# Position rows first, third tile embedded behind the second, second tile's copy amid the first norm, bias in ten rows

## What was changed

The load of the position rows moves to the front of its DMA queue. The first load of the marks takes four tiles' columns where it took two. The bias comes in as 10 rows of 128 where it was 128 rows of 10, and the store of its parts is issued ahead of the third tile's patches. On VectorE the halving of a patch tile is cut in two; the high half of tile 2 goes between the variance and the shift of tile 0, the rest behind. On TensorE tile 2 is embedded straight behind tile 1 (its low half of patches is waited for only ahead of the last six matmuls), tile 3 takes its old place, and three filler matmuls follow the turning of tile 1. On ScalarE `copy_h` loses the squares, which become `squares_a`, and the copies of tiles 1 and 2 move ahead.

```diff
--- before.py
+++ after.py
@@ -176,8 +176,8 @@
         wtok_s = sb("wtok_s", [P, TKC, D])
         base_s = sb("base_s", [3 * BASE, D + 2])
         wqkv_s = sb("wqkv_s", [P, KC, 3 * D])
-        braw, brest = sb("braw", [P, BIASES // P]), sb("brest", [P, BIASES // P])
-        bpart = sb("bpart", [P, len(PARTS), BIASES // P], BF16)
+        braw, brest = sb("braw", [BIASES // P, P]), sb("brest", [BIASES // P, P])
+        bpart = sb("bpart", [BIASES // P, len(PARTS), P], BF16)
         bias_s = sb("bias_s", [BP, BIASES], BF16)
         wo_s = sb("wo_s", [P, KC, D])
         wfc_s = sb("wfc_s", [P, KC, MLP])
@@ -438,20 +438,20 @@
             third = lambda c: slice(c * CHUNK, (c + 1) * CHUNK)
             half = TKC // 2
             marks = sel.bitcast(BF16)
+            sp.dma_start(base_s[:], base).then_inc(w_in["tok"], 16)
             sp.dma_start(wtok_s[:, third(0), :], wtok[:, third(0), :]).then_inc(first_in[0], 16)
             sp.dma_start(patch_s[0][:, third(1), :], patches[0, :, third(1), :]).then_inc(first_in[1], 16)
             sp.dma_start(wtok_s[:, third(2), :], wtok[:, third(2), :]).then_inc(first_in[2], 16)
-            sp.dma_start(base_s[:], base).then_inc(w_in["tok"], 16)
-            sp.dma_start(sel16[:, 0:2 * P], marks[:, 0:2 * P]).then_inc(marks_in[0], 16)
+            sp.dma_start(sel16[:, 0:4 * P], marks[:, 0:4 * P]).then_inc(marks_in[0], 16)
             sp.dma_start(patch_s[1][:, 0:half, :], patches[1, :, 0:half, :]).then_inc(patch_in[1], 16)
+            sp.wait_ge(bias_made, 5)
+            sp.dma_start(parts.rearrange("n (p j) -> p n j", j=P), bpart[:]).then_inc(bias_out, 16)
             sp.dma_start(raw_patch[2], patches[2]).then_inc(raw_in[2], 16)
-            sp.wait_ge(bias_made, 5)
-            sp.dma_start(parts.rearrange("n (p j) -> p n j", p=P), bpart[:]).then_inc(bias_out, 16)
             sp.wait_ge(ones_made, 2)
             sp.wait_ge(bias_out, 16)
             for n, q in enumerate(PARTS):
                 sp.dma_start(bias_s[q:q + 1, :], parts[n:n + 1, :]).then_inc(bias_in, 16)
-            sp.dma_start(sel16[:, 2 * P:TP], marks[:, 2 * P:TP]).then_inc(marks_in[1], 16)
+            sp.dma_start(sel16[:, 4 * P:TP], marks[:, 4 * P:TP]).then_inc(marks_in[1], 16)
 
             def load_gu(s, e):
                 for h in range(2):
@@ -715,6 +715,8 @@
                 act.activation(h_all[:, s.n, :], ps_tok(s.n)[:, 0:D], ACT.Copy,
                                scale=1 / (SPLIT * PSPLIT) if s.n in SPLIT_TILES else 1.0,
                                accum_out=total[:, 0, s.n:s.n + 1]).then_inc(h_copied, 1)
+
+            def squares_a(s):
                 act.wait_ge(h_copied, s.times(1, 1))
                 squares(0, s.n, h_all[:, s.n, :], a_stats)
 
@@ -813,20 +815,24 @@
 
             halve_tok()
             copy_h(Step(0, 0))
+            squares_a(Step(0, 0))
             act.wait_ge(w_in["consts"], 32)
             act.activation(col2[:], colc[:, COL_LN2W:COL_LN2W + 2 * KC], ACT.Copy, scale=XSPLIT).then_inc(col2_made, 1)
             norm_a(Step(0, 0))
+            copy_h(Step(0, 1))
             scale_xh(Step(0, 0))
+            squares_a(Step(0, 1))
             turn_xn(Step(0, 0))
-            copy_h(Step(0, 1))
+            copy_h(Step(0, 2))
+            squares_a(Step(0, 2))
             negate_qk(Step(0, 0))
             exp_qk(Step(0, 0))
             copy_v(Step(0, 0))
             norm_a(Step(0, 1))
             scale_xh(Step(0, 1))
-            copy_h(Step(0, 2))
             turn_xn(Step(0, 1))
             copy_h(Step(0, 3))
+            squares_a(Step(0, 3))
 
             def gelu_shared(j):
                 act.wait_ge(sgu_done, j + 1)
@@ -875,6 +881,7 @@
                     act.wait_ge(col2_made, 1)
                 for n in soon:
                     copy_h(Step(0, n))
+                    squares_a(Step(0, n))
                 if t + 2 < TILES:
                     norm_a(s.off(2))
                     scale_xh(s.off(2))
@@ -1057,10 +1065,13 @@
                     ve.scalar_tensor_tensor(wtok16[1][:, part, :], wtok_s[:, part, :], SPLIT, wtok16[0][:, part, :],
                                             ALU.mult, ALU.subtract).then_inc(toklo_made, 1)
 
-            def halve_patch(t):
+            def high_of_patch(t):
 
                 ve.wait_ge(raw_in[t], 16)
                 ve.tensor_scalar(patch16[t][0], raw_patch[t], PSPLIT, None, ALU.mult).then_inc(phi_made, 1)
+
+            def rest_of_patch(t):
+
                 ve.wait_ge(phi_made, t - 1)
                 ve.scalar_tensor_tensor(patch16[t][1], raw_patch[t], PSPLIT, patch16[t][0], ALU.mult, ALU.subtract).then_inc(plo_made, 1)
 
@@ -1070,6 +1081,8 @@
                 squares = spread[:, 0, 0:1]
                 ve.wait_ge(a_stats, 1)
                 ve.tensor_scalar(one(tmp, 0), squares, 1 / D, EPS, ALU.mult, ALU.add).then_inc(var_made, 1)
+
+                high_of_patch(2)
                 ve.wait_ge(root_made, 1)
                 ve.scalar_tensor_tensor(one(tmp, 4), one(rstd, 0), one(rstd, 0), squares, ALU.mult, ALU.mult).then_inc(v_passed, 1)
                 ve.tensor_tensor(one(shift, 0), one(rstd, 0), less[:, 0, 0:1], ALU.mult).then_inc(a_shift, 1)
@@ -1077,9 +1090,10 @@
                 ve.tensor_scalar(one(tmp, 5), one(tmp, 4), 1 / D, EPS, ALU.mult, ALU.add).then_inc(var_made, 1)
 
             rest_of_tok()
-            halve_patch(2)
             first_shift()
-            halve_patch(3)
+            rest_of_patch(2)
+            high_of_patch(3)
+            rest_of_patch(3)
             for k in range(KC):
                 part = slice(k * MLP, (k + 1) * MLP)
                 ve.wait_ge(fc_in[k], 16)
@@ -1519,17 +1533,20 @@
                 else:
                     pe.wait_ge(h_copied, t - 1 if t < TILES - 1 else t)
                 if t == 2:
+                    pe.wait_ge(toklo_made, 3)
+                if t == 4:
                     pe.wait_ge(marks_in[1], 16)
-                    pe.wait_ge(toklo_made, 3)
                 pe.matmul(ps_tok(t)[:, 0:D], sel16[:, t * P:(t + 1) * P], base16, start=True, stop=False)
                 if t in SPLIT_TILES:
-                    pe.wait_ge(plo_made, t - 1)
+                    pe.wait_ge(phi_made, t - 1)
                     products = [(patch16[t][b][:, k, :], wtok16[a][:, k, :]) for b, a in ((0, 0), (0, 1), (1, 0)) for k in range(TKC)]
                 else:
                     if t >= 4:
                         pe.wait_ge(late_in[s.par], 16 * ((t - 2) // 2))
                     products = [(patch_s[s.par][:, k, :], wtok_s[:, k, :]) for k in range(TKC)]
                 for n, (x, w) in enumerate(products):
+                    if t in SPLIT_TILES and n == 2 * TKC:
+                        pe.wait_ge(plo_made, t - 1)
                     last = pe.matmul(ps_tok(t)[:, 0:D], x, w, start=False, stop=(n == len(products) - 1))
                 last.then_inc(tok_done, 1)
 
@@ -1689,6 +1706,7 @@
             keep_busy(WARM)
             embed_first()
             embed(1)
+            embed(2)
             pe.wait_ge(w_in["consts"], 32)
             turn_xh(Step(0, 0))
             keep_busy(3)
@@ -1697,9 +1715,9 @@
             pe.wait_ge(xnT_made, 1)
             project_qk(Step(0, 0))
             project_v(Step(0, 0))
-            embed(2)
+            embed(3)
             turn_xh(Step(0, 1))
-            embed(3)
+            keep_busy(3)
 
             def turn(t, soon=(), late_on=()):
 
@@ -2002,7 +2020,7 @@
     ws = [f["L0_attn_%s_w" % n] for n in "qkv"]
     bs = [f["L0_attn_%s_b" % n] for n in "qkv"]
     a["wqkv"] = chunks(np.concatenate(ws))
-    a["bias"] = np.concatenate(bs + [f["L0_attn_o_b"], f["L0_attn_proj_b"]]).reshape(P, -1)
+    a["bias"] = np.concatenate(bs + [f["L0_attn_o_b"], f["L0_attn_proj_b"]]).reshape(-1, P)
     a["wo"] = chunks(f["L0_attn_o_w"])
     a["wfc"] = chunks(f["L0_attn_fc_w"])
     a["wproj"] = chunks(f["L0_attn_proj_w"])
```

## The computation

```python
h = patches(x) @ tok_W.T + tok_b            # 36 patches of each of 32 images, and a class token
h = concat([class_token, h]) + pos_embedding # 1184 tokens of 256
h = h + attn_block(layernorm(h))             # inside: layernorm * w + b, q/k/v, elu + 1,
                                             # 16 heads mixed per token, o, layernorm, MLP
h = h + moe(layernorm(h))                    # 16 experts, each takes its 148 best tokens, + shared MLP
```

## Where the time went without the edit

| what | before |
|---|---|
| time, median of 3 (lowest, highest) | 441.36 us (440.52, 444.35) |
| the profiled execution: its time, its span | 443.61 us, 441.7 us |
| busy share: TensorE, VectorE, ScalarE, GpSimd | 94%, 79%, 65%, 45% |
| TensorE busy in the first three slices of 11 us, in tenths | 6, 7, 9 |
| granted clock of TensorE there, in tenths | 9, 8, 9 |
| HBM traffic over the span | 157 GB/s |

### Profiler output for the unedited kernel

The page is one execution under the profiler, slowest core; times in us unless marked ns, Lnnn a source line. Parts: engine busy times, 40 slices in busy tenths (PEclk is TensorE's granted clock), DMA queues, the critical chain, the costliest instruction groups (busy, mean ns, idle before and its releaser), DMA issues. The chain is left out here.

```text
span 441.7 us, 11110 instructions
## 1 busy us (share of the span) xinstructions
PE 414.1 (94%) x4168; PEld 368.6 (83%) x4168; DVE 350.0 (79%) x550; ACT 285.8 (65%) x682; POOL 199.6 (45%) x238
## 2 busy tenths in 40 slices
PE   6799999999999998997999999999999999999980
PEld 3477888888988886886778799999999999999970
DVE  2799999899999998326997587888887888888830
ACT  2465576987897774866541066677667777777740
POOL 1237555776458025321350424555554555555322
PEclk9899999999999998999999999999999999999996
DMA  8802492000000000005302388888998999997411
GB/s 283 315 21 71 142 328 120 14 0 13 13 13 1 13 13 0 15 26 201 105 1 96 102 266 310 304 306 307 296 303 285 319 321 328 333 339 250 112 22 15
DMA packets 21055, 69.82 MB, mean 158 GB/s; under 512 B 4666, under 2 KB 11812, under 8 KB 14620
## 3 DMA queue, kind: packets, MB, share of 16 engines
q1 hardware_dynamic: 14828, 60.92, 39.4%
q0 software_dynamic: 4608, 5.41, 6.3%
q10 hardware_dynamic: 1584, 3.03, 1.8%
HBM read 64.02 MB, written 5.33 MB: 157 GB/s over the span
## 5 line engine op out<-in xcount | busy, mean ns | idle before, releaser
L629 POOL DMA_INDIRECT xg<-token_rows,slot_g x32 | 41.9, 1309 | 71.6 <-DVE slot_g L1406 46.4
L640 POOL DMA_INDIRECT out_rows<-scratch,slot_s x32 | 50.4, 1574 | 37.0 <-ACT scratch L989 30.0
L1900 PE MATMUL bank<-scratch,wfc_s 128*128 128x148 f16 x512 | 52.6, 227 | 1.1 <-DVE scratch L1305 1.1
L1900 PE MATMUL bank<-scratch,wsh_s 128*128 128x148 f16 x512 | 52.6, 227 | 0.0
L958 ACT ACTIVATE scratch<-bank 128x296 f32<-128x296 f32 x64 | 26.5, 414 | 40.3 <-PE bank L1900 37.6
L1900 PE MATMUL bank<-scratch,wproj_s 128*128 128x148 f16 x256 | 50.6, 227 | 0.0
L1255 DVE SCALAR_TENSOR_TENSOR wproj_s<-wex_s,wfc_s 128x1024 f16<-128x1024 f32 x32 | 39.1, 1226 | 12.5 <-ACT wfc_s L847 9.7
L1925 PE MATMUL bank<-scratch,wex_s 128*128 128x148 f32 x312 | 48.3, 297 | 0.2
L1900 PEld LDWEIGHTS bank<-scratch,wfc_s 128*128 128x128 f16 x512 | 42.0, 98 | 1.7 <-issue 1.2
L1900 PEld LDWEIGHTS bank<-scratch,wsh_s 128*128 128x128 f16 x512 | 42.1, 98 | 0.5
L1925 PEld LDWEIGHTS bank<-scratch,wex_s 128*128 128x128 f32 x312 | 41.2, 190 | 1.3 <-issue 0.5
(11 more groups left out here) (233 smaller groups left out, 1038.4 us busy)
## 6 DMA issues: line engine op xcount, KB each, us to landing
wex_s<-in_wex SPq DMA_DIRECT2D x48, 1024.0 KB, 5.4
patch_s<-in_patches SPq DMA_DIRECT2D x6, 384.0 KB, 3.1
token_rows<-y_s SPq DMA_DIRECT2D x10, 128.0 KB, 1.7
out_rows<-h_all SPq DMA_DIRECT2D x5, 256.0 KB
wex_s<-in_wfc ACTq DMA_DIRECT2D x2, 512.0 KB, 9.7
wproj_s<-in_wproj SPq DMA_DIRECT2D x1, 1024.0 KB, 8.0
wex_s<-in_wsh SPq DMA_DIRECT2D x1, 1024.0 KB, 7.0
wqkv_s<-in_wqkv ACTq DMA_DIRECT2D x1, 768.0 KB, 8.2
```

The source lines that it names most:

```text
L629: gp.indirect_dma_start(xg[s.par][:, k, :], None, rows, bass.IndirectOffsetOnAxis(slot_g[s.par][:, k:k + 1], 0))\
L640: gp.indirect_dma_start(out, bass.IndirectOffsetOnAxis(slot_s[s.par][:, k:k + 1], 0), eo[2 * s.par + k], None, compute_op=ALU.add).then_in ...
L1900: last = pe.matmul(dst[p % 2][:, x * C:(x + 1) * C], w16(s.par, a, piece)[:, lo:lo + P], x16[s.par][b][:, k, :], start=(n == 0), stop=(n = ...
```

## A guess before measuring

The start of VectorE's first combine was taken to set the time. Rows 0.4 and halving 1.3, less 0.6, net 1.1; with 1.5 for the clock, together 2.6 us: 438.7 us predicted, range 436.8 to 440.8.

## On the chip

Run time stayed within half a per cent, down by 0.33%.

The changed kernel took 440.9 us (median of 22 runs, 439.61 to 442.37); the kernel before, timed in the same rounds, 442.29 us (22 runs, 440.24 to 446.37). The ratio is 0.9967, 95% interval 0.9953 to 0.9981: about 1.5 us less (0.0033 x 442.29), where 2.7 had been forecast (441.36 - 438.7). The median of 441.36 us that the forecast started from was of three runs; over 22 runs it is 0.9 us higher.

The account below looks back on a forecast made before the run.

Parts of the forecast that it names:

- The load of the position rows first in its queue: First tile's last matmul waits 0.79 us for the position rows; loading them first was to save about 0.4 us.
- The variance no longer held up by the patches' halving: On VectorE, splitting the third tile's halving was to start the first tile's variance at 12.54 instead of 13.81, about 1.3 us.
- The 2.91 us in which TensorE stood idle ahead of the first projection: With this hole filled, the first projection and the filler ahead run at full clock: about 1.5 us gained.
- less 0.6 given back to that embedding: Third tile's embedding now precedes the first tile's transposes and waits for its low halves: 0.6 us lost, net 1.1.
- the passage to the end: After VectorE's first combine, TensorE keeps ahead of VectorE, so the gain should pass through to the end.
- The bias transfer: At the kernel's start: it was not the last wait and brings nothing by itself.
- way to slower: Third tile's patches, issued behind the bias store, land late; first norm and projection wait 5 us, giving 444 us.

## Review

### Why the predicted gain was too large

The main cause of the outcome: the change brings the first attention products some 2 us forward (3.12 us in the traces, of which about one is the late landing of a load in the traced execution before), and part of that is given back at a new idle time of TensorE, behind which the clock fell in the traced execution and cost 1.4 us; 1.5 us of gain are left (ratio 0.9967, interval 0.9953 to 0.9981), where 2.7 were forecast. The forecast time, 438.7 us, was 2.2 us under the measured 440.9: 1.3 us of that lie in the gain, and 0.9 in the starting point, a median of three runs (441.36 us) that over 22 runs is 442.29.

The forecast said that the time turns on when VectorE starts its first combine, and summed three terms before it.

- *The load of the position rows first in its queue, 0.4 us.* Right in kind and somewhat small: with the load put back alone, the combine came 0.68 us later and the median rose from 440.90 to 441.59 us, a rise within the spread of both.
- *The variance no longer held up by the patches' halving, 1.3 us.* The variance now starts as soon as the squares are ready, at 11.04 us instead of 13.81. But of those 2.77 us nearly one belongs to the execution that was traced: the kernel before with fillers put into TensorE's program behind this stage, so with the same code up to there, started its variance at 12.86. What is left, 1.8 us, is near the 1.7 that these two terms were to bring. Terms were read to a tenth of a microsecond from one execution whose first loads can land a microsecond apart.
- *The 2.91 us in which TensorE stood idle ahead of the first projection filled with the third tile's embedding, and the clock kept, 1.5 us, less 0.6 given back to that embedding.* The clock was right: with nothing but twelve filler matmuls in that idle time the kernel before did its projection in 1.88 instead of 3.03 us, reached the combine 1.33 us sooner after the variance, and took 0.9976 of its time (0.9954 to 0.9998). In the changed kernel variance to combine is 8.73 us against 9.08, so only 0.35 us of it arrives, not 0.9. The embedding is the smaller part of that: TensorE starts the first tile's transposes 0.87 us after ScalarE begins to scale that tile, against 0.65 before, so 0.2 us and not 0.6. The larger part, 0.8 us, lies between the variance and that scaling (3.06 us against 2.28), where the forecast put nothing. The shift comes 0.3 us later behind the variance, because the high half of the patches stands ahead of it (and VectorE idled 0.52 us for their load); and GpSimd's second inverse root takes 1.29 us instead of 0.80. All six traced kernels with the new order show 1.29 to 1.44 us there, the two with the old order 0.80 and 0.81; why is not shown.

*The step that failed is the passage to the end.* The forecast took it for good that TensorE keeps ahead of VectorE and that what is gained passes through. TensorE does get ahead, too far: the embedding that filled the old idle time had also been its work while VectorE made the first products, and three fillers do not replace it. TensorE stood idle for 2.02 us instead of 0.84, the granted clock behind that was 0.52, and sixteen transposes took 3.56 us instead of 1.94. A lead of 3.12 us became 1.78 and stayed so. With eight fillers in that idle time the transposes took 1.97 us and the kernel 440.07 us (ratio 0.9955); that its median lies below the changed kernel's is not beyond the spread of both, but the trace shows the 1.4 us come back, and eleven of the changed kernel's 22 executions took longer than the longest of the twelve with these fillers. It is not lost every time: of four traced kernels with this idle time two lost the clock, both with the bias loaded and stored as 10 rows of 128, and the two with the bias as 128 rows of 10 (the wide bias) kept it. Whether one and the same kernel now loses it and now keeps it, no trace here shows. The changed kernel's timed executions speak for it: the eight with a mean granted clock of 0.988 or more took 439.61 to 440.58 us, the four at 0.980 or 0.981 took 441.38 to 442.25, and with the fillers none of twelve was under 0.984; but a mean over a whole execution does not show where the clock fell. The Trainium skill says in "TensorE: Matmul & The Clock Gate", Part 1, that the moment at which the clock rises in a row of matmuls varies from run to run. The 14 filler matmuls that open TensorE's program, alike in all eight kernels, took 4.50 to 6.00 us, which agrees by their durations, though the profile's granted clock reads 1.00 there.

An estimate from these numbers: 3.12 us at the combine, less 0.95 for the traced execution's late rows, less 1.4 in half of the executions, leaves 1.5 us, near the 1.4 to 1.5 measured. The half is taken from two of four traced kernels and was not measured, so the agreement is a check on the sizes and no proof. By it the forecast sum of 2.6 us lost about 0.4 ahead of the combine and 0.7 behind it.

*The bias transfer was said to bring nothing by itself.* That step was wrong for this order of loads. With the bias wide again and all else as changed, the kernel took 444.02 us, 1.0048 of the kernel before: the third tile's patches, queued behind the bias store, landed at 15.9 instead of 11.7 us, and the first norm waited for them. This is the very way to slower that the forecast named, at its price (444 us); it failed to see that the store in ten rows is what keeps it away. With the patches ahead of the wide store the kernel took 440.95 us, a ratio of 0.9979 (0.9952 to 1.0006). In "DMA: Bandwidth & Descriptors", the section "Two DMAs through the same engine are not ordered", the Trainium skill says that descriptors of one queue start in order on an engine; the patches, landing 11.2 us after their issue behind the wide store, 7.3 behind the one of ten rows and 7.6 ahead of the wide store, fit that.

Whether moving the third tile's embedding pays at all stays open. With it put back the trace was as far ahead as the changed kernel's (2.20 us against 1.78 at the second tile's transposes), but the median was 441.56 us, and the intervals overlap (0.9966 to 1.0014 against 0.9953 to 0.9981).

### What to carry to other kernels

When work is moved into an idle time of an engine, look at the place it came from: the engine will be idle there instead, and on TensorE it may lose its clock as well; put a filler there (in this kernel's trace that kept the clock), or try to split the moved work, which was not run here. A load that a chain waits for should not stand behind a store of hundreds of small pieces on the same queue. And before terms of half a microsecond are summed from one trace, see how far the first loads' landing differs between two executions.

### What the runs showed of the hardware

After an idle time of TensorE of 2.02 us the granted clock was 0.52 and 0.59 in two traces and 1.00 in two others; after 0.74 to 0.84 us it stayed at 1.00 in three of three. In the two that lost it the clock fell a little into the transposes behind the idle time: it was 0.66 over their first 0.38 us in one and 1.00 over their first 0.5 us in the other, and then 0.50.

A store of 7.5 KB from 128 partitions, 60 bytes of each in three pieces, was seen as done by its queue 8.7 to 10.5 us after its issue; the same bytes from 10 partitions took 5.2 us in the changed kernel.
